# A transformer block with modulated norms on eight cores: gate sums kept in another tile, score steps issued in pairs, earlier maxima, context left in PSUM

**Trace summary.** One profiled execution on the slowest core, in us unless ns is written; L12 is line 12 of the kernel. 1 busy time (PEld: TensorE's weight loads), 2 busy tenths in 40 slices (PEclk: granted clock), 3 DMA queues, 4 the chain that ended last, 5 costly groups with the idle time before them and its releaser, 6 DMA issues.

```text
span 221.1 us, 4554 instructions; the slowest of 8 cores (211.7 to 221.1 us)
## 1 busy us (share of the span) xinstructions
PE 198.1 (90%) x1476; PEld 150.6 (68%) x1476; DVE 138.8 (63%) x256; ACT 90.1 (41%) x132; POOL 105.2 (48%) x93
## 2 busy tenths in 40 slices
PE   6988799989999992899989999998999979999970
PEld 6966479867779971586754655655665668999950
DVE  5533978769784872167876199999488773111141
ACT  2015525326715711122197658766464145222220
POOL 7620558406903470008999949387454141322220
PEclk9999999999999997599999999999999999999998
DMA  5999958968783983006469980593000000000002
GB/s 121 301 314 330 339 213 193 242 186 182 176 308 68 236 157 163 0 3 164 121 190 294 338 314 14 148 353 122 3 0 3 2 1 0 3 0 0 3 4 98
DMA packets 8521, 31.54 MB, mean 143 GB/s; under 512 B 1968, under 2 KB 2992, under 8 KB 6704
## 3 DMA queue, kind: packets, MB, share of 16 engines
q1 hardware_dynamic: 6512, 28.06, 41.3%
q0 software_dynamic: 1056, 2.62, 5.4%
q10 hardware_dynamic: 928, 0.54, 1.1%
HBM read 22.82 MB, written 0.52 MB: 106 GB/s over the span
## 4 chain that ended last, share of the span: by engine, by line
PE 51%; DMA 14%; POOL 9%; DVE 9%; issue 7%; SPq 4%; ACT 2%; ACTq 1%; DVEq 0%; POOLq 0%
PE S L691 9%; DMA w_raw<-wq 8%; PE S L552 7%; PE A L565 5%; PE M L701 5%; PE A L448 4%; PE M L528 4%; DMA q_stack<-q_stage 3%; PE A L581 3%; POOL k_stack L1138 3%; DMA k_stack<-stage 3%; SPq L277 2%; PE A L459 2%; POOL psum L1177 2%; POOL wp_raw L1165 2%
## 5 line engine op out<-in xcount | busy, mean ns | idle before, releaser
L926 DVE TENSOR_REDUCE half_max<-M 128x1 f32<-128x512 f32 x64 | 42.9, 688 | 22.5 <-PE M L528 21.4
L845 ACT ACTIVATE probs<-S 128x1024 f32<-128x1024 f32 x32 | 32.4, 1023 | 15.0 <-PE S L552 8.1
L1177 POOL TENSOR_TENSOR psum<-probs 128x1024 f32<-128x1024 f32 x12 | 28.9, 2414 | 14.6 <-ACT probs L845 14.3
L528 PE MATMUL M<-k_stack,q_stack 96*128 96x512 f32 x64 | 27.6, 433 | 1.3 <-DVE half_max L926 1.3
L277 POOL DMA_DIRECT2D k_stack<-stage x16 | 8.9, 563 | 35.4 <-DVE stage L920 35.4
L552 PEld LDWEIGHTS S<-q_stack,k_stack 97*128 97x128 f32 x128 | 17.8, 189 | 10.4 <-issue 9.9
L552 PE MATMUL S<-q_stack,k_stack 97*128 97x256 f32 x128 | 22.6, 299 | 1.2 <-ACT q_stack L801 0.6
L691 PEld LDWEIGHTS S<-xs,ffn_w_r 128*128 128x128 f32 x160 | 20.3, 190 | 0.8
L691 PE MATMUL S<-xs,ffn_w_r 128*128 128x256 f32 x160 | 20.7, 282 | 0.0
L995 DVE TENSOR_SCALAR_CACHE_REDUCE ffn_w_r<-ffn_int 128x704 fp32r<-128x704 uint32 x24 | 20.2, 877 | 0.0
L565 PE MATMUL A<-probs,v 128*32 128x256 f32 x256 | 19.8, 389 | 0.0
(11 more groups left out here) (120 smaller groups left out, 392.2 us busy)
## 6 DMA issues: line engine op xcount, KB each, us to landing
wmod_sb<-wmod SPq DMA_DIRECT2D x6, 1024.0 KB, 10.4
xin<-x SPq DMA_DIRECT2D x4, 1024.0 KB, 9.8
k_stack<-stage SPq DMA_DIRECT2D x32, 128.0 KB, 3.9
ffn_int<-wg SPq DMA_DIRECT2D x1, 2816.0 KB, 13.8
ffn_int<-wu SPq DMA_DIRECT2D x1, 2816.0 KB, 21.4
ffn_int<-wd SPq DMA_DIRECT2D x1, 2816.0 KB, 12.4
k_stack<-stage POOLq DMA_DIRECT2D x16, 128.0 KB, 3.7
wp_raw<-wproj SPq DMA_DIRECT2D x1, 1024.0 KB, 7.4
```

Source lines behind the costliest of these rows:

```text
L528: pe.matmul(M[:, n % 2, :], q_stack[b][0:STACK, hg, h, qt * P:(qt + 1) * P], k_stack[b][0:STACK, hg, h, half * BANK:(half + 1) * BANK], st ...
L845: nc.scalar.activation(probs[:, u % PSLOTS, :, :].rearrange("p h t -> p (h t)"), S[:, u % 2 * 2:u % 2 * 2 + 2, :].rearrange("p h t -> p (h ...
L926: nc.vector.tensor_reduce(half_max[:, g, h, qt, half:half + 1], M[:, n % 2, :], AX.X, ALU.max).then_inc(max_done, 1)
L1177: nc.gpsimd.tensor_tensor(psum2[:, j % 2, :, :], probs[:, 2 * j % PSLOTS, :, :], probs[:, (2 * j + 1) % PSLOTS, :, :], ALU.add).then_inc(p ...
```

**Timings so far.**

| what | value |
|---|---|
| median of 3 runs | 223.37 us (223.0 to 225.35) |
| profiled execution, its own time | 222.67 us |
| its span (slowest core, core 2) | 221.1 us |
| spans of the 8 cores | 211.7 to 221.1 us |
| TensorE matmul busy | 198.1 us, 90% |
| VectorE busy | 138.8 us, 63% |
| GpSimd busy | 105.2 us, 48% |
| ScalarE busy | 90.1 us, 41% |
| chain that ended last, by engine | PE 51%, DMA 14%, POOL 9%, DVE 9%, issue 7% |

**Reference program.**

```python
mod = (_silu(L0_c) @ L0_wmod).reshape(B, 6, 1, -1)
sa, ca, ga, sb, cb, gb = (mod[:, 0], mod[:, 1], mod[:, 2], mod[:, 3], mod[:, 4], mod[:, 5])
ga = (2 * (ga >= 0) - 1) * jnp.maximum(jnp.abs(ga), 0.25)      # gb in the same way
h = _layernorm(x) * (1 + ca) + sa
x = x + ga * attention(h)     # softmax(q k^T / sqrt(32)) v, 16 heads, then Wproj and bproj
h = _layernorm(x) * (1 + cb) + sb
x = x + gb * ffn(h)           # weights (int - 128) * scale; silu(gate) * up, then down
```

**Patch.** The raw sums of the two gates (`gate_raw`) move from the place of `q_stage` to that of the modulation's partial products, so ScalarE no longer waits for the queries' transfers before it writes them; the copy of a later partial product waits for the finished gates. GpSimd multiplies the gates before it issues the last keys' transfers, not after. The attention loop issues the scores of two units, then the two context products; the rounds of its first group lie in units 0 to 3 (3 each) and the maxima are turned at kt 4, not 6. The context of the first three groups is written back to its PSUM bank. The last 8 weight pieces lie in units 24 to 26, not 24 to 31. One-element activations ahead of the attention loop and behind it use the Exp and Silu functions early.

```diff
-PIECES_IN = {u: 1 for u in range(UNITS - 3 * PIECES, UNITS)}
+PIECES_IN = {u: 1 for u in range(NKT, NKT + 2 * PIECES)} | {3 * NKT: 2, 3 * NKT + 1: 3, 3 * NKT + 2: 3}
-TURN_AT = NKT - 2
+TURN_AT = NKT // 2
-STEP_ROUNDS = (2, 2, 2, 2, 2, 2, 0, 0) + (2, 2, 0, 0, 0, 0, 0, 0)
+STEP_ROUNDS = (3, 3, 3, 3, 0, 0, 0, 0) + (2, 2, 0, 0, 0, 0, 0, 0)
...
-    partial, _ = place("partial", [P, 2, D], FP32)
+    partial, at_partial = place("partial", [P, 2, D], FP32)
+    gate_raw, _ = place("gate_raw", [P, 2, D], FP32, at=at_partial)
...
-    gate_raw, _ = place("gate_raw", [P, 2, D], FP32, at=at_wraw + 8 * KT * KV)
...
+    def ctx_home(g):
+        return A[:, g % 2, 0:OWN] if g < NG - 1 else ctx[:, :]
...
 # TensorE, pv(u)
-                wait(pe, ctx_ready, (g - 1) * OT)
+                wait(pe, ctx_lo_ready, (g - 1) * OT)
...
 # TensorE, the attention loop
-        for u in range(UNITS):
+        for u in range(0, UNITS, 2):
             g, kt = u // NKT, u % NKT
-            rounds = rounds_of(u)
-            if kt > 0 or g == 0:
-                scores(u)
-                for n in rounds[:1]:
-                    max_scores(n)
+            rounds = [*rounds_of(u), *rounds_of(u + 1)]
+            if kt == 0 and g > 0:
+                pv(u - 2)
+            scores(u)
+            scores(u + 1)
+            for n in rounds[:1]:
+                max_scores(n)
...
             if u >= 2:
-                pv(u - 2)
-            if kt == 0 and g > 0:
-                scores(u)
-                for n in rounds[:1]:
-                    max_scores(n)
+                if kt > 0 or g == 0:
+                    pv(u - 2)
+                pv(u - 1)
             for n in rounds[1:2]:
                 max_scores(n)
-            if u >= 4 and u % 2 == 0:
+            if u >= 4 and not direct((u - 4) // 2):
                 den((u - 4) // 2)
+            if kt == 0 and g > 0:
+                den(u // 2 - 1)
             for n in rounds[2:]:
                 max_scores(n)
...
 # ScalarE
             if kind == "P":
+                wait(act, gates_ready, 1 if i in (CB, SB) else 0)
...
             else:
-                wait_queries(act, 1)
                 nc.scalar.activation(gate_raw[:, i - GA, :], bank, ACT.Copy).then_inc(bank_free[n % 2], 1)
...
         def high_ctx(g):
-                act.wait_ge(ctx_ready, g * OT + half + 1)
+                act.wait_ge(ctx_ready, g * OT + half + 1 if g == NG - 1 else (g + 1) * OT)
-                nc.scalar.activation(ctx_hi[:, g % 2, at], ctx[:, at], ACT.Copy).then_inc(ctx_hi_ready, 1)
+                nc.scalar.activation(ctx_hi[:, g % 2, at], ctx_home(g)[:, at], ACT.Copy).then_inc(ctx_hi_ready, 1)
...
+                if use == ("V", 3, 0):
+                    nc.scalar.activation(spare[:, :], ones[:, 0:1], ACT.Exp)
...
+        nc.scalar.activation(spare[:, :], ones[:, 0:1], ACT.Silu)
         high_ctx(NG - 1)
...
 # GpSimd
-        restack_keys(pool, NCH - 1, range(2, 3), k_copied)
         pool.wait_ge(gates_sized, 1)
         nc.gpsimd.tensor_tensor(gates[:, :, :], gates[:, :, :], gate_raw[:, :, :], ALU.mult).then_inc(gates_ready, 1)
+        restack_keys(pool, NCH - 1, range(2, 3), k_copied)
```

More of the change, by code:

```diff
@@ L131, in build @@
     rstd, _ = place("rstd", [P, CT], FP32)
+    spare, _ = place("spare", [P, 1], FP32)
     minus_half, _ = place("minus_half", [P, CT], FP32)
@@ L650, in _ @@
             if kt == TURN_AT and g + 1 < NG:
-                turn_m(g + 1, rounds.start)
+                turn_m(g + 1, rounds_of(u).start)
         pv(UNITS - 2)
@@ L662, in _ @@
         proj(NG - 1)
-        pe.wait_ge(ctx_ready, (NG - 1) * OT)
+        pe.wait_ge(ctx_lo_ready, (NG - 1) * OT)
         pe.wait_ge(exp_done, UNITS)
@@ L964, in scale_ctx @@
             wait(dve, ctx_lo_ready, g * OT)
-            nc.vector.tensor_tensor(ctx[:, at], A[:, g % 2, at], rden[:, at], ALU.mult).then_inc(ctx_ready, 1)
+            nc.vector.tensor_tensor(ctx_home(g)[:, at], A[:, g % 2, at], rden[:, at], ALU.mult).then_inc(ctx_ready, 1)
         def low_ctx(g, half):
             at = slice(half * P, (half + 1) * P)
-            dve.wait_ge(ctx_hi_ready, g * OT + half + 1)
-            nc.vector.tensor_tensor(ctx_lo[:, g % 2, at], ctx[:, at], ctx_hi[:, g % 2, at].bitcast(FP32), ALU.subtract).then_inc(ctx_lo_ready, 1)
+            dve.wait_ge(ctx_hi_ready, g * OT + half + 1 if g == NG - 1 else (g + 1) * OT)
+            nc.vector.tensor_tensor(ctx_lo[:, g % 2, at], ctx_home(g)[:, at], ctx_hi[:, g % 2, at].bitcast(FP32), ALU.subtract).then_inc(ctx_lo_ready, 1)
         gate_rows, gate_in = (t[:, :, :].rearrange("p g n -> p (g n)") for t in (gates, gate_raw))
```

**After the run.** Slower: a run takes 1.2% more time than it did.

The changed kernel takes 226.75 us (median of 20 runs, 223.79 to 245.97) beside 223.63 us before (20 runs, 222.19 to 225.35). The ratio is 1.012, 95% interval 1.0085 to 1.0156: slower by 1.2%, clear of the noise though small. The profiled execution has a span of 225.1 us on its slowest core, core 6; before it was 221.1 us on core 2. Ratios here leave out executions in which a die was held at a lower clock than the other (the changed kernel's median is 226.39 us without them); medians are of all executions.

A forecast was written before the change was run, and what follows sets the result against it. The prediction took the early wait and low clock to lie on the path that sets the end, and VectorE as attention's nearest limit. Savings of 6.8 + 1 + 1.6 = 9.4 us from 223.4 gave 214 us, between 208 and 218.5.

The forecast's parts named there:

- Issuing the scores in pairs and turning the maxima earlier: In attention: spares TensorE some waits while VectorE's load is unchanged, counted at about 1 us saved.
- the nearest limit of attention: In attention: VectorE, busy all of 7.60 us from 140.8 to 148.4 us, with weight pieces and divisions ScalarE waits for.
- The gates' sums no longer wait for the queries' transfers: Before the last chunk's keys: TensorE's 4.1 us idle and its lower clock in the key projection go, 6.8 us saved.
- The last pieces of the ffn weights' conversion: Behind the last unit: four VectorE instructions, 1.62 us, leave the chain by moving to the group's front, 1.6 us saved.
- The way to the other side: In attention: pairs' scores wait for earlier exponentials and pieces hold context; 1 us in each of 16 pairs, 230 us; slower 0.03.
- The other half of that rival: Third group: eight pieces in three units hold its context and ScalarE's last exponentials; no separate size; chance of slower 0.03.

**Why the prediction was wrong.**

The forecast was 214 us, between 208 and 218.5, with a chance of 0.03 for slower; the kernel takes 226.75 us, 1.2% more than before. Attention below is the time from the start of the first exponential to the end of the last, on one core. The turn is TensorE's step that makes a row of the maxima of the next group, and the copy is ScalarE's, which takes that row to `q_stack`.

**The main cause.** Issuing the scores of two units together took away the slack in which ScalarE copied the turned maxima. ScalarE does its work in order, and the copy, which needs the turn, stood ahead of the exponential of key tile 5, for which the scores of key tile 7 wait. TensorE waited 1.8 us for it in each of three groups, 5.5 us in all, on every core. Behind the first two of these waits it mostly worked at half clock (a granted clock of 0.57 to 0.66 in the next 4 us, in 14 of 16 cases), behind the third at 1.00. Moving the copy behind that one exponential, with nothing else changed, brought 226.75 down to 220.73 us and attention from 63.3 to 56.8 us on the least disturbed cores. Putting only the loop back to one unit at a time, with the copy left where it was, gave 217.35 us.

**The second cause.** Six rounds of maxima for each pair of scores, in place of two for each unit, brought a longer stretch at half clock. On three cores the granted clock was 0.50 from 108 to 120 us, on a fourth 0.73 and then 0.50 from 112 to 120, and attention on these four took 66.5 to 68.3 us instead of 63.3. With two rounds a unit alone put back, no core was below 0.99 in any 4 us from 100 to 116 us, and the kernel took 224.29 us; with that and the copy moved, 216.8 us. So the rounds cost 2.5 us alone and 3.9 us beside the moved copy. How they bring the clock down is not shown: all eight cores had the same pauses ahead of it (2.68 to 2.82 us of work from 104 to 108 us), and the gates' sums moved alone, with two rounds a unit, had such stretches too.

**The step that failed.** Issuing the scores in pairs and turning the maxima earlier was to spare TensorE some waits, counted at about 1 us. This term had the wrong sign: in place of saving 1 us, attention took at least 7 us more on every core and 12 more on the slowest. The prediction took VectorE, busy 7.60 of 7.60 us in one window, for the nearest limit of attention. But in the first turn of the changed kernel, from 121.0 to 124.4 us on the slowest core, VectorE does nothing, and TensorE waits for ScalarE. The order of ScalarE's program, which the diff left alone and against which the diff moved TensorE's, wasn't gone through for a whole group.

**What was right.** The gates' sums no longer wait for the queries' transfers. That was put at 6.8 us (4.1 us of idle TensorE and 2.7 us of half clock). On the slowest core of each kernel the first scores start at 103.47 instead of 110.71 us, 7.2 us earlier. The size holds for the slowest core alone: the core that waited least before started them at 101.64 us, and after the change at 102.76. An Exp table load of 1.28 us, moved ahead of attention by a one-element activation, was not counted and came on top: the first exponential starts 8.5 us earlier. The Trainium skill, "ScalarE: Activation LUTs", section "What ACT_TABLE_LOAD costs", gives about 1283 ns for the load itself, as this trace shows, and 1380 ns more for a drain; in the trace of before the first exponential follows 0.01 us behind the load, and after the change the load starts 0.02 us behind the copy ahead of it and the one-element activation 0.01 us behind the load, so no drain shows here.

**What was too large.** The last pieces of the ffn weights' conversion, four VectorE instructions of 1.62 us on the chain, were to save 1.6 us at the end. They left the chain, and the time from the last exponential to the end stayed: 52.1 us before, 52.4 after. Before, TensorE's last denominators ended at 170.54 us and the reciprocal behind the pieces, which needs them too, began at 170.88, so at most 0.34 us was to be had. The two lines of the kernel before, core 2:

```profile
169.93 0.61 PE L581 MATMUL A<-probs,ones 128*32 128x256 f32 x8
170.88 0.96 DVE L956 RECIPROCAL rden<-A 128x128 f32<-128x128 f32 x1
```

**The way to the other side.** The prediction named it: scores of a pair waiting for exponentials of the pair before. Put at 1 us in each of 16 pairs, it came as 1.8 us in three, where the copy stood between. The other half of that rival, eight pieces of the weights' conversion that hold back the third group's context, did not happen: ScalarE's two waits for context on the slowest core (2.2 and 1.4 us) lie behind the last unit.

**What stays open.** With the gates' sums moved alone, a core that keeps its clock has 55.8 to 56.2 us of attention, and two profiled cores of another execution had 63.3 us at half clock; the medians of its two runs were 223.04 and 221.86 us, and 3 of 12 executions took less than 217 us. Why the clock falls there on some cores and not on others was not found. With the copy moved and two rounds a unit, and with the loop unit by unit, 3 of 4 and 2 of 4 executions took less than 217 us; why these hold the gain more often is open, and 4 executions are few.

**What to carry to other kernels.**

When one engine's loop is reordered, write out one whole period of the programs that answer it, instruction by instruction: an unchanged copy in another engine's in-order program can turn from hidden to binding once the first engine has no other work to put in between. Before work is credited with leaving the chain, look at when the next releaser ends, for only the distance to it can be gained. And with eight cores, count the gain on the slowest of them, with the clock that each may have.

**What the runs showed of the hardware.**

Half the granted clock can last long while TensorE is busy without a pause in the profile: with the gates' part alone, core 4 was busy 4.00 of 4.00 us in each window from 104 to 116 us at a granted clock of 0.56, 0.50 and 0.50, and its attention took 63.3 us beside 55.9 us on core 5, which did the same work. What stood ahead of the fall was 3.11 us of work in 4.00 us; core 5 did 3.12 us in 4.00 from 104 to 108 us and kept 1.00.

The same pause need not be followed by the same clock on one core either. In the changed kernel core 6 worked 1.50, 1.51 and 1.51 us in the 3.3 us from each of its three turns to the end of the wait, at a granted clock of 1.00; in the 4 us behind them the clock was 0.57, 0.57 and 1.00.
